# Three moves in an adaLN block on eight cores: low input pieces between norm steps, one load queued earlier, one memset placed later

**Trace summary.** The page is one execution under the profiler, slowest core; times in us unless marked ns, Lnnn a source line. Parts: engine busy times, 40 slices in busy tenths (PEclk is TensorE's granted clock), DMA queues, the critical chain, the costliest instruction groups (busy, mean ns, idle before and its releaser), DMA issues.

```text
span 255.3 us, 3068 instructions; the slowest of 8 cores (251.4 to 255.3 us)
## 1 busy us (share of the span) xinstructions
PE 238.2 (93%) x1195; PEld 193.8 (76%) x1195; DVE 133.9 (52%) x243; ACT 86.4 (34%) x148; POOL 65.3 (26%) x64
## 2 busy tenths in 40 slices
PE   5868999999769999999999899999999999999992
PEld 4627788458557888887789899888888888888892
DVE  6778244527992962296227713434897264226231
ACT  2206868330001234541118953335401124450000
POOL 5204789502030050018007984032030000000000
PEclk9999999999997999999999999999999999999999
DMA  6999999797300357000040160022000004000211
GB/s 104 290 345 316 268 351 317 212 268 236 126 0 3 137 201 248 3 0 0 15 150 1 82 252 0 0 98 80 0 0 0 3 0 166 0 3 3 81 42 49
DMA packets 11924, 28.39 MB, mean 111 GB/s; under 512 B 1111, under 2 KB 2407, under 8 KB 10880
## 3 DMA queue, kind: packets, MB, share of 16 engines
q1 hardware_dynamic: 11216, 26.81, 32.5%
q0 software_dynamic: 512, 1.12, 1.7%
q10 hardware_dynamic: 176, 0.21, 0.2%
HBM read 22.82 MB, written 5.83 MB: 112 GB/s over the span
## 4 chain that ended last, share of the span: by engine, by line
PE 78%; DMA 9%; DVE 8%; POOL 2%; issue 1%; SPq 1%; ACT 0%; DVEq 0%; ACTq 0%
PE ps_h L951 11%; PE ps_h L953 11%; PE ps_h L952 11%; PE ps_o L959 10%; PE ps_o L961 9%; PE ps_o L960 9%; DMA x_sb<-in_x 4%; DMA early<-in_L_cond_ffada_w 4%; DVE stats L559 2%; PE ps_x L925 2%; PE ps_o L1036 2%; PE ps_o L1037 1%; PE ps_o L1038 1%; PE ps_h L1022 1%; PE ps_h L1024 1%
## 5 line engine op out<-in xcount | busy, mean ns | idle before, releaser
L592 DVE TENSOR_TENSOR h_lo<-whole,h_hi 128x512 fp32r<-128x512 f32 (+1 forms) x40 | 29.1, 727 | 59.1 <-ACT h_hi L446 59.0
L959 PE MATMUL ps_o<-w_hi,h_hi 128*128 128x512 f32 (+1 forms) x128 | 51.4, 401 | 0.0
L951 PE MATMUL ps_h<-y_hi,w_hi 128*128 128x512 f32 x128 | 50.1, 392 | 0.0
L953 PE MATMUL ps_h<-y_hi,w_lo 128*128 128x512 f32 x128 | 49.9, 389 | 0.0
L961 PE MATMUL ps_o<-w_hi,h_lo 128*128 128x512 f32 (+1 forms) x128 | 49.8, 389 | 0.0
L952 PE MATMUL ps_h<-y_lo,w_hi 128*128 128x512 f32 x128 | 49.8, 389 | 0.0
L960 PE MATMUL ps_o<-w_lo,h_hi 128*128 128x512 f32 (+1 forms) x128 | 49.7, 388 | 0.0
L445 ACT ACTIVATE whole<-ps_h,b_all 128x512 f32<-128x512 f32 (+1 forms) x40 | 26.1, 652 | 57.1 <-PE ps_h L953 49.0
L961 PEld LDWEIGHTS ps_o<-w_hi,h_lo 128*128 128x128 f32 x128 | 24.4, 191 | 5.1
L959 PEld LDWEIGHTS ps_o<-w_hi,h_hi 128*128 128x128 f32 x128 | 24.5, 191 | 4.9 <-issue 0.2
L424 ACT ACTIVATE y_hi<-ps_x 128x512 fp32r<-128x512 f32 (+1 forms) x16 | 8.8, 549 | 57.3 <-PE ps_x L925 44.1
(11 more groups left out here) (143 smaller groups left out, 307.8 us busy)
## 6 DMA issues: line engine op xcount, KB each, us to landing
raw<-in_L_cond_ff_w SPq DMA_DIRECT2D x3, 1024.0 KB, 15.0
x_sb<-in_x SPq DMA_DIRECT2D x3, 1024.0 KB, 6.1
out<-x_sb SPq DMA_DIRECT2D x3, 1024.0 KB, 4.2
early<-in_L_cond_ffada_w SPq DMA_DIRECT2D x4, 512.0 KB, 11.3
raw<-in_L_cond_ada_w SPq DMA_DIRECT2D x2, 1024.0 KB, 12.8
raw<-in_L_cond_ssm_w SPq DMA_DIRECT2D x2, 1024.0 KB, 11.9
raw<-in_L_cond_bwd_w SPq DMA_DIRECT2D x2, 1024.0 KB, 9.5
x_sb<-in_x SPq DMA_DIRECT2D x2, 512.0 KB, 7.2
```

What stands on the lines that cost most here:

```text
L592: nc.vector.tensor_tensor(h_lo[:, m, 0:width], whole[:, m % 2, 0:width], h_hi[:, m, 0:width].bitcast(F32), ALU.subtract).then_inc(pipe.h_l ...
L951: nc.tensor.matmul(to, cut_hi, hi, start=(k == 0), stop=False)
L953: last = nc.tensor.matmul(to, cut_lo, hi, start=False, stop=(k == K - 1))
L959: nc.tensor.matmul(to, hi, w2_hi[:, m, part], start=(m == 0), stop=False)
```

**Old kernel.**

| what | value |
|---|---|
| median of 3 runs | 257.15 us (256.54 to 257.39) |
| the profiled execution | 257.12 us; span of its slowest core, 5, 255.3 us |
| spans of the eight cores | 251.4 (core 4) to 255.3 us (core 5) |
| TensorE busy | 238.2 us, 93% of the span |
| VectorE, ScalarE, GpSimd busy | 133.9, 86.4, 65.3 us |
| chain that ended last | TensorE 78%, DMA 9%, VectorE 8%, GpSimd 2% |
| granted clock, mean of the span | core 5: 0.993; cores 3 and 4: 1.000 |

**Reference program.**

```python
m = mask[:, :, None]
shift, scale, gate_msa = split(silu(t) @ ada_w + ada_b)
norm = layernorm(x) * (1 + scale) + shift
norm = where(m, norm, 0)
fwd = gelu(norm @ ssm_w1 + ssm_b1) @ ssm_w2 + ssm_b2
bwd = gelu(norm @ bwd_w1 + bwd_b1) @ bwd_w2 + bwd_b2      # the flips cancel out
x = x + gate_msa * where(m, fwd + bwd, 0)
shift, scale, gate_mlp = split(silu(t) @ ffada_w + ffada_b)
ff_norm = layernorm(x) * (1 + scale) + shift
out = x + gate_mlp * (gelu_tanh(ff_norm @ ff_w1 + ff_b1) @ ff_w2 + ff_b2)
```

**Modification.** Three things are moved, and the work stays the same. The load of x of tile 1 is issued ahead of x of the SSM tile and of the first SSM weights. The four low input pieces of tile 1 are no longer taken in one go behind `based(0)` but one by one: the first ahead of the SSM tile's scale, the second in the middle of it, the third behind the product for gate_b2, the fourth behind `based(0)`. GpSimd zeroes `over`, where masked rows are gathered later, behind all sixteen low pieces of the ring instead of after the ninth. The helpers `scale` and `low_input` take the columns or chunks to work on.

```diff
@@ sync
             sp.wait_ge(w2_lo_ready, HALF)
+            sp.wait_ge(parts_done, 3)
+            load_x(1)
             sp.dma_start(xa, x_cols[:, J * LAST:J * LAST + J, :]).then_inc(xa_in, DMA)
             sp.wait_ge(w2_lo_ready, M)
             sp.dma_start(raw[:, 3, :, :], w1_columns(ssm_w1)).then_inc(ssm_in[0], DMA)
-            sp.wait_ge(parts_done, 3)
-            load_x(1)
             sp.wait_ge(b2_summed, 1)
@@ gpsimd
                 nc.gpsimd.tensor_tensor(to, ring_raw(i), cut.bitcast(F32), ALU.subtract).then_inc(ring_lo_ready, 1)
-                if i == M:
-                    nc.gpsimd.memset(over, 0.0).then_inc(over_zeroed, 1)
+            nc.gpsimd.memset(over, 0.0).then_inc(over_zeroed, 1)
@@ vector
-            def scale(pipe, t, tokens, to, by):
+            def scale(pipe, t, tokens, to, by, columns=range(J)):
                 dve.wait_ge(pipe.mean_done, J * t + J)
-                for j in range(J):
+                for j in columns:
@@
-            def low_input(pipe, t, banks=(0, 1, 0, 1), of=ps_x, width=W):
-                for k in range(K):
+            def low_input(pipe, t, banks=(0, 1, 0, 1), of=ps_x, width=W, chunks=range(K)):
+                for k in chunks:
                     dve.wait_ge(pipe.y_hi_ready, K * t + k + 1)
@@
             dve.wait_ge(tables_ready, 4)
-            scale(a, 0, xa, xa, scale_a)
+            low_input(b, 1, chunks=(0,))
+            scale(a, 0, xa, xa, scale_a, (0, 1))
+            low_input(b, 1, chunks=(1,))
+            scale(a, 0, xa, xa, scale_a, (2, 3))
             dve.wait_ge(ff_b2_in, DMA)
             nc.vector.tensor_tensor(gate_b2, gate_b2, gate_b, ALU.mult).then_inc(gate_b2_ready, 1)
+            low_input(b, 1, chunks=(2,))
             dve.wait_ge(gate_b2_ready, 1)
             based(0)
-            low_input(b, 1)
+            low_input(b, 1, chunks=(3,))
             normal(a, 0, xa, shift_a)
             gate_tile(0)
```

**Outcome.** Faster: a run takes 2.7% less time than it did.

The changed kernel takes 249.92 us (median of 4 runs, 249.49 to 251.41), against 256.93 us for the kernel before in the same session (4 runs, 256.54 to 257.39). The ratio is 0.9729, with a 95% interval of 0.9701 to 0.9756: about 7 us less. The forecast was 250.5 us.

The account below looks back on a forecast made before the run. The prediction took TensorE to bound the kernel, except for three holes; 1.9 + 2.6 + 1.8 + 1.1 = 7.4 us on the profiled core, 6.5 us off the slowest, gave 250.5 us, range 248.3 to 252.8 us.

Parts of the forecast that it names:

- the first hole: TensorE's 1.89 us wait before tile 1's first turn, for VectorE's norm; predicted to close, giving 1.9 us.
- The load: Load of x of tile 1, issued at the same moment but ahead of two others; predicted to land at 54 to 56 us.
- The second hole: TensorE's 2.58 us wait before tile 1's third turn, for a low input piece; interleaving the pieces was to give 2.6 us.
- The sum: Predicted gain on the profiled core, 1.9 + 2.6 + 1.8 + 1.1 = 7.4 us.
- The clock: TensorE's granted clock of 0.62 over 4 us behind the 2.58 us wait; no drop expected, 1.8 us more on the profiled core.
- the two terms: Predicted 2.6 us for the wait for the first low input piece and 1.8 us for the clock drop behind it.
- The memset: GpSimd's 1.82 us memset ahead of a ring_lo piece TensorE awaits; moved after 156 us, predicted to give 1.1 us.
- The slowest core: Core 4, with smaller holes and its clock kept, predicted to set about 249 us, from 255.3, 6.5 us less.
- The other side: VectorE's waits for high pieces delay gate_tile and first hidden pieces, with late SSM x: about 259 us; chance of slower 0.02.

**Why the prediction was right, and where one of its steps missed.**

**The main cause.** The change made the kernel faster by 7 us (ratio 0.9729) because TensorE, which sets the time, lost its three waits in the middle of the program and the drop of its clock behind one of them. On core 5 the waits were 1.89 us for tile 1's norm, 2.58 us for a low input piece and 1.09 us for a low piece of the ring; all three are gone, and the granted clock at 77 to 81 us rose from 0.62 to 1.00. The early load of x of tile 1 closes the first hole and, on most cores, the second too. The spread low pieces close the second even when the load is late, so the two moves overlap. On top of the late memset (256.39 us on one chip), the early load alone gave 253.28 us and the spreading alone 253.23 us, some 3.1 us each. Both together, on another chip, gave 251.34 us, where the kernel without the spreading took 251.46 us. By the mean span of all cores the load is worth more: 248.6 us with it alone, 249.7 us with the spreading alone, 253.2 us with neither. The late memset, moved alone, gave 1.4 us.

**The load: right.** The prediction said that x of tile 1 would be issued at the same moment and land at 54 to 56 us on the profiled core, because the two loads of 1 MB each in front of it were gone, and that the norm would end by 64.5 us, ahead of the turn. It landed after 5.6 us, at 53.6 us, a little ahead of the forecast, and the norm ended at 62.1 us. The Trainium skill, in "DMA: Bandwidth & Descriptors", section "Queues, rings and completion order", says that each DMA engine takes the descriptors of a ring in their order. By that rule a load pays for the bytes issued ahead of it, and the trace agrees: the same load took 11.1 us behind two others and 5.6 us ahead of them. When only the load was put back, the first hole came back on seven of eight cores, 1.1 to 3.9 us.

**The second hole: closed, but credited to the wrong move.** The prediction gave its 2.6 us, and the clock behind it, to the spreading of the low pieces. That step missed. With the low pieces back in one go behind based(0) and the load early, the first piece of core 1 started at 71.57 us instead of 75.36 us and the turn at 72.90 us did not wait; one core had 0.3 us left, none had a drop of the clock behind it, and the time was 251.46 us against 251.34 us with the pieces spread. On another chip the same kernel took 253.28 us, and a core whose x landed late had 1.20 us of the hole left. So what the spreading adds to the early load is not 2.6 + 1.8 us but 0.1 us by the medians beside each other, and some 1.6 us on the cores with the lowest mean clock (six cores of 250.3 to 251.6 us without it, six of 249.2 to 249.7 us with it). With the load late and the pieces spread, no core had a second hole either. The prediction took the 2.6 us as the spreading's gain from what stood directly in front of the piece; it did not count that the early load moves all of VectorE's chain up by 5.6 us first. The sum was not harmed, since either way the hole is counted once.

**The clock: right in kind and nearly in size.** The prediction expected no drop once the hole was gone, worth 1.8 us on the profiled core. Ten or twenty matmul calls put into the hole kept the clock at 1.00 from 77 to 81 us on all eight cores, where it had dropped on five. The price is 1.3 to 1.6 us: before, the third and fourth turns were 4.6 to 4.9 us apart on the five cores with the drop (4.82 us on core 5), and 3.2 to 3.3 us on the three without. On core 5 the hole and the slow matmuls together, from the first turn to the next layer, took 17.20 us before and 12.81 us after, 4.4 us as the two terms have it; the 0.2 us between lie at the edges of the hole. The Trainium skill, in "TensorE: Matmul & The Clock Gate", section "What's actually happening", describes two levels, 1.2 GHz after idling and 2.4 GHz when busy, and a monitor whose window runs freely, not tied to the kernel. The trace agrees with the two levels: matmuls of 512 columns came every 0.43 or 0.23 us. And by that a hole need not cost the same on each core: cores 3 and 7 kept 1.00 in the same execution behind the same 2.6 us. Which cores drop in an execution was not predicted.

**The memset: right.** It was to give 1.1 us, with slack until the gathers. Moved alone, it gave 1.4 us (ratio 0.9945, 0.9913 to 0.9976: 0.6 to 2.2 us), TensorE waited for no ring piece, and the first gather still came 11.05 us after the memset, when a store had landed.

**The slowest core: near, by a wrong core.** The prediction took core 4, with the smallest gain, to be the slowest at 249 us. It gained 3.6 us, not 2.6 (247.8 us): besides its 1.5 and 1.1 us it also lost 0.8 us of a 1.0 us wait in a stage of tables behind 50 us. The change did not touch that wait; it varies from core to core and run to run (0.2 us on most cores, 1.2 us on one core with the load put back). Core 5 gained 8.2 us where the sum had 7.4; 0.4 us of it was there before the first turn of tile 1. The slowest span was core 1's, 248.2 us. It had a clock of 0.79 from 14 to 22 us and came to its first turn of tile 1 at 66.92 us, the others at 65.4 to 66.0 us; the prediction had no such cost. That the time came out only 0.6 us under the forecast is in part luck.

**The other side did not come.** VectorE was to be held up by its waits for the high pieces, with the gate and the first hidden pieces late. It did wait, 3.8 us in four waits on core 5, and x of the SSM tile, issued 7.4 us later than before, was there when VectorE came to it at 62.06 us. The first hidden pieces started at 84.54 us, against 91.24 us before, which is as much earlier as TensorE is.

**What to carry to other kernels.**

When an engine is late for the engine that sets the time, go back along its chain to what started it late before reordering its work: here one load moved ahead in the queue moved VectorE's work up by 5.6 us and left the reordering 0.1 us of the time in a direct comparison. Look at the slowest cores too: on those with the lowest mean clock the kernel with the reordering was some 1.6 us faster. Two moves that close the same hole must not be added; each has to be costed on top of the other. A hole in TensorE's work can cost more than its length: here up to 1.6 us of slow matmuls behind 2.6 us of idling, on some cores only, and the slowest core counts.

**What was not expected of the hardware.**

- The first hole varies widely: with the load late and the pieces spread, TensorE waited for tile 1's norm 1.1 to 3.9 us on seven cores of one execution, and in the worst the clock was 0.50 over the next 4 us. The spans of that execution were 248.1 to 254.5 us. With the load early no core had this hole, and the spans were 247.1 to 248.2 us in the changed kernel and 247.0 to 248.9 us with the low pieces put back, in the better of its two runs.
- What is left of the spread comes partly from the start, where the change does nothing: a low clock at 14 to 22 us was seen on one to four cores in the trace of every kernel here but the one before. In the changed kernel core 1, the slowest, had a clock of 0.56 at 16 to 18 us and 0.72 at 18 to 21 us, in a stage with short waits for tables and weights (granted clock is the third number from the end):

```profile
16.00:18.00 2.00, 2.00 (x5) 1.06 (x6) 0.28 (x1) 0.00 (x0) 0.00 (x0) 0.56 1.05 342
18.00:21.00 3.00, 2.82 (x16) 1.05 (x15) 2.87 (x5) 1.15 (x2) 1.87 (x2) 0.72 1.00 321
```

- A matmul call of 128 columns in float32 was two instructions; ten calls took 2.39 us and twenty 4.62 us, so filling a hole has to be sized by what a call measures.
